# A mixture, attention, mixture kernel: tail folded into the last expert stage, part of the causal mask moved to VectorE, weight rests and residual rows kept in DRAM

## The diff under test

- Tail: `combine_out` goes. The last expert stage gathers rows of a DRAM tensor `both_tok` that holds normalized row and residual row side by side, multiplies by a gate for each slot (brought into the order of the slots by the routing stage's marks product, in three bfloat16 parts), adds the residual and scatters straight to the output; slots without a token are left out by a bounds check.
- Residual rows: x goes to `both_tok` during attention, one sequence at a time, the last one in the second routing stage.
- Weight rests: the first expert stage stores them in DRAM, the second routing stage loads them and no longer computes them.
- Routing, second time: xn has two buffers, and the loops over sequences are unrolled.
- Searches in attention: for a diagonal unit with one head the mask product is left out, and VectorE adds a mask 512 wide and takes the maximum in one operation.
- Expert stages: four buffers for output rows instead of two; in the last one eight for gathered rows.
- One memset of ones goes from GpSimd to VectorE.

```diff
# attention: search
-def seek(nc, k, q, kk, bank, unit):
+def seek(nc, k, q, kk, bank, unit, mask_here=True):
     pieces, keys = unit
+    masked = on_diagonal(unit) and mask_here
     for m, (hd, i, h) in enumerate(pieces):
...
-    hd, i, h = pieces[0]
-    if i // HB == h:
+    if masked:
         out = bank[:, 0:len(pieces) * keys].rearrange("q (m n) -> q m n", n=keys)
         last = nc.tensor.matmul(out[:, :, keys - P:keys], k.ident_bf[:],
...
-                    keep_largest(nc, k, bank, SEARCHES[n]).then_inc(side_used[at.bank], 1)
+                    pieces, keys = SEARCHES[n]
+                    if masked_by_vector(SEARCHES[n]):
+                        hd, i, h = pieces[0]
+                        nc.vector.tensor_tensor_reduce(
+                            bank[:, 0:keys], bank[:, 0:keys], wide_mask[:, HALF - keys:HALF], 1.0, -3e38,
+                            ALU.add, ALU.max, top[:, h, hd, i:i + 1]).then_inc(side_used[at.bank], 1)
+                    else:
+                        keep_largest(nc, k, bank, SEARCHES[n]).then_inc(side_used[at.bank], 1)
...
+        def masked_by_vector(unit):
+
+            return on_diagonal(unit) and len(unit[0]) == 1
# attention: SyncE
+                if G % GROUPS == 0 and G:
+                    for j in range(SEQ_BLOCKS):
+                        projected = place["project", G // GROUPS - 1, j]
+                        sp.wait_ge(side_used[projected.bank], projected.used)
+                    store_x(sp, k, G // GROUPS - 1)
# route, second time
-        xn = sb("xn", [P, SEQ_BLOCKS, D])
+        XN_RING = 1 if first else 2
+        xn_all = sb("xn", [P, XN_RING * SEQ_BLOCKS, D])
...
+                load_rest(0)
+                for b in range(B):
+                    store(b)
+                    for e in range(b + 1, E if b == B - 1 else b + 2):
+                        load_rest(e)
+                store_x(sp, k, B - 1)
+                sp.wait_ge(rest_in, 16 * 2 * E)
+                sp.wait_ge(k.x_stored, 16 * B)
...
-            for n in range(WEIGHT_PARTS):
+            for n in range(WEIGHT_PARTS if first else 0):
                 dve.wait_ge(raw_in[1], E // 2 * WEIGHT_PARTS * 16)
...
+            if not first:
+                for n in range(3):
+                    nc.vector.tensor_tensor(at_gate[:, :, n, :], at_block[:, :, 0, :],
+                                            gate_part[n][:].unsqueeze(2).broadcast_to([P, BLOCKS, SLOT_BLOCKS]),
+                                            ALU.mult)
...
+                if not first:
+                    last = nc.tensor.matmul(slots_ps[:, MARKS:, :], at_row[:, j, :], at_gate[:, j, :, :],
+                                            start=False, stop=(j == BLOCKS - 1), skip_group_check=True)
...
-            with pool.Fori(0, E // 2 - 1) as i:
-                rest_of_weights(i, 0)
-                rest_of_weights(i, 1)
-            rest_of_weights(E // 2 - 1, 0)
+            if first:
+                with pool.Fori(0, E // 2 - 1) as i:
+                    rest_of_weights(i, 0)
+                    rest_of_weights(i, 1)
+                rest_of_weights(E // 2 - 1, 0)
# experts
+            if not last_stage:
+                for e in range(E):
+                    sp.dma_start(k.w1_rest_saved[:, e * KD:(e + 1) * KD, :],
+                                 k.w1_rest[:, e * KD:(e + 1) * KD, :].bitcast(F32)).then_inc(k.rest_saved, 16)
+                    sp.dma_start(k.w2_rest_saved[:, e * KH:(e + 1) * KH, :],
+                                 k.w2_rest[:, e * KH:(e + 1) * KH, :].bitcast(F32)).then_inc(k.rest_saved, 16)
+                sp.wait_ge(k.rest_saved, 16 * 2 * E)
...
+                if last_stage:
+                    nc.gpsimd.indirect_dma_start(
+                        out=k.out_tok, out_offset=where, in_=y_rows[u][:], in_offset=None,
+                        bounds_check=N_TOK - 1, oob_is_err=False).then_inc(y_out[u], 16)
...
+            def finish(j, n, times):
+
+                if not last_stage:
+                    return
+                if not isinstance(j, int) or j >= Y_RING:
+                    dve.wait_ge(y_out[n % Y_RING], 16 * times)
+                dve.wait_ge(y_biased, j + 1)
+                nc.vector.scalar_tensor_tensor(y_rows[n % Y_RING][:], y_part[:], k.slot_gate[:, bass.ds(j, 1)],
+                                               x_rows[n % RING][:, D:2 * D], ALU.mult, ALU.add).then_inc(y_copied, 1)
...
                 for half, units in halves:
                     dve.wait_ge(h_rounded, j * 2 + (half + 1))
                     nc.vector.tensor_tensor(h_rest[u][:, units, :], h_cols[u][:, units, :], h_high[u][:, units, :],
                                             ALU.subtract).then_inc(h_split, 1)
+                if not (isinstance(j, int) and j == 0):
+                    finish(j - 1, (n - 1) % STEP, times)
                 if more:
                     rest_of_x(j + 2, u)
# stages
     mixture(nc, k, 1)
-    combine_out(nc, k)
```

More of the change, by code:

```diff
@@ L178, in route, with xn, later_sequences @@
             b1_rows = sb("b1_rows", [E * KH, P])
-        with ExitStack() as early:
-            raw = [early.enter_context(nc.sbuf_tensor(f"raw{n}_{layer}", [P, PSUM_F32], F32))
-                   for n in range(2 * WEIGHT_PARTS)]
+        if first:
+            with ExitStack() as early:
+                raw = [early.enter_context(nc.sbuf_tensor(f"raw{n}_{layer}", [P, PSUM_F32], F32))
+                       for n in range(2 * WEIGHT_PARTS)]
         at_row = sb("at_row", [P, BLOCKS, P], BF16)
         MARKS = 3
-        at_block = sb("at_block", [P, BLOCKS, MARKS, SLOT_BLOCKS], BF16)
         past = sb("past", [P, SLOT_BLOCKS, E])
+        if first:
+            at_block = sb("at_block", [P, BLOCKS, MARKS, SLOT_BLOCKS], BF16)
+        else:
+            at_block, at_gate = (
+                xn_all[:, u * SEQ_BLOCKS:(u + 1) * SEQ_BLOCKS, :].rearrange("p j d -> p (j d)").bitcast(BF16)
+                [:, 0:BLOCKS * MARKS * SLOT_BLOCKS].rearrange("p (i m s) -> p i m s", m=MARKS, s=SLOT_BLOCKS)
+                for u in range(XN_RING))
+        def xn(b, blocks):
+            at = b % XN_RING * SEQ_BLOCKS if XN_RING > 1 else 0
+            return xn_all[:, at + blocks.start:at + blocks.stop, :]
+        def later_sequences(engine, begin, end, turn):
+            if first:
+                with engine.Fori(begin, end) as b:
+                    turn(b)
+            else:
+                for b in range(begin, end):
+                    turn(b)
         turned = [ps(f"turned{u}", [P, 2, KD, P]) for u in range(2)]
@@ L201, in route @@
         xn_made = sem("xn_made")
-        xn_out = sem("xn_out")
+        xn_out = [sem(f"xn_out{u}") for u in range(XN_RING)]
         turned_made = sem("turned_made")
@@ L217, in route @@
         slots_made = sem("slots_made")
[L218 to L221, removed]
+        b1_made = sem("b1_made") if first else None
+        raw_in = [sem(f"raw_in{u}") for u in range(2)] if first else None
+        rest_in = None if first else sem("rest_in")
+        rounded = sem("rounded") if first else None
+        rest_made = sem("rest_made") if first else None
         PAIRS = SEQ_BLOCKS // 2
@@ L241, in store, with load_rest @@
                     sp.wait_ge(xn_made, b * SEQ_BLOCKS + (h + 1) * HB)
-                    sp.dma_start(k.xn_rows[bass.ds(b * SEQ_BLOCKS + h * HB, HB), :, :].rearrange("i p d -> p i d"),
-                                 xn[:, h * HB:(h + 1) * HB, :]).then_inc(xn_out, 16)
-            if not first:
-                load_weights(0)
[L247 to L253, removed]
+                    rows = k.xn_rows if first else k.both_rows[:, :, 0:D]
+                    sp.dma_start(rows[bass.ds(b * SEQ_BLOCKS + h * HB, HB), :, :].rearrange("i p d -> p i d"),
+                                 xn(b, slice(h * HB, (h + 1) * HB))).then_inc(xn_out[0 if first else b % XN_RING], 16)
+            def load_rest(e):
+                sp.dma_start(k.w1_rest[:, e * KD:(e + 1) * KD, :].bitcast(F32),
+                             k.w1_rest_saved[:, e * KD:(e + 1) * KD, :]).then_inc(rest_in, 16)
+                sp.dma_start(k.w2_rest[:, e * KH:(e + 1) * KH, :].bitcast(F32),
+                             k.w2_rest_saved[:, e * KH:(e + 1) * KH, :]).then_inc(rest_in, 16)
+            if first:
+                store(0)
+                load_weights(0)
+                with sp.Fori(1, B) as b:
+                    store(b)
+                    load_weights(b)
+            else:
+                load_rest(0)
+                for b in range(B):
+                    store(b)
+                    for e in range(b + 1, E if b == B - 1 else b + 2):
[3 more added lines that the diff above has]
+                sp.wait_ge(k.x_stored, 16 * B)
+            for u in range(XN_RING):
+                sp.wait_ge(xn_out[u], 16 * (B // XN_RING) * HALVES)
         @block.scalar
@@ L357, in _, with turn @@
             measure(1)
-            with dve.Fori(1, B - 1) as b:
```

(24 more changed lines are left out.)

185 lines of the change are left out of this document (98 added, 87 removed).

## What the kernel has to compute

```python
# x: (4, 1024, 256); 8 experts, 256 -> 512 -> 256, top 1; 16 heads of 16
def ffn(x, Wr, br, W1, b1, W2, b2):
    tokens = x.reshape(-1, 256)
    probs = softmax(tokens @ Wr + br)
    expert = argmax(probs); max_prob = probs[expert]
    h = relu(einsum('td,edh->teh', tokens, W1) + b1)
    y = einsum('teh,ehd->ted', h, W2) + b2
    return (y[expert] * max_prob).reshape(x.shape)
def attn(x, W_key, W_query, W_value, W_proj):   # causal, 16 heads
    scores = where(causal, q @ k.T * hd ** -0.5, -inf)
    return proj(softmax(scores) @ v)
x = x + 0.5 * ffn(layernorm(x)); x = x + attn(layernorm(x)); x = x + 0.5 * ffn(layernorm(x))
```

## The kernel as it stood

| | us |
|---|---|
| median of 3 runs | 1176.7 (1172.9 to 1177.58) |
| profiled execution, its own time | 1175.48 |
| its span | 1173.8 |
| TensorE busy | 956.7 (82%) |
| VectorE busy | 844.7 (72%) |
| ScalarE busy | 569.0 (48%) |
| GpSimd busy | 405.3 (35%) |
| DMA | 121.56 MB |

### One profiled run, no edit

The page is one execution under the profiler, slowest core; times in us unless marked ns, Lnnn a source line. Parts: engine busy times, 40 slices in busy tenths (PEclk is TensorE's granted clock), DMA queues, the critical chain, the costliest instruction groups (busy, mean ns, idle before and its releaser), DMA issues. The chain is left out here.

```text
span 1173.8 us, 21895 instructions
## 1 busy us (share of the span) xinstructions
PE 956.7 (82%) x6399; PEld 588.4 (50%) x6400; DVE 844.7 (72%) x1925; ACT 569.0 (48%) x993; POOL 405.3 (35%) x558
## 2 busy tenths in 40 slices
PE   4518999918886699999999999999998542999970
PEld 2317998817764234444443444444434321898960
DVE  6795777738898488867886778867850876777754
ACT  3513444415543456665665666655676210444430
POOL 2744555433333122211221222211222382455530
PEclk9658999959999799999998999999999765999995
DMA  8712222233874965522454555422000671222218
GB/s 296 226 52 91 75 74 76 63 116 130 299 234 183 168 84 71 86 46 37 74 73 73 74 73 73 74 43 32 20 20 1 196 234 26 87 72 76 72 54 286
DMA packets 91201, 121.56 MB, mean 104 GB/s; under 512 B 11088, under 2 KB 61296, under 8 KB 90864
## 3 DMA queue, kind: packets, MB, share of 16 engines
q1 hardware_dynamic: 78640, 95.85, 34.7%
q0 software_dynamic: 7488, 20.46, 5.6%
q10 hardware_dynamic: 4992, 4.22, 1.1%
HBM read 76.32 MB, written 43.78 MB: 102 GB/s over the span
## 5 line engine op out<-in xcount | busy, mean ns | idle before, releaser
L855 DVE TENSOR_REDUCE top_scores<-side 128x1 f32<-128x512 f32 (+3 forms) x570 | 350.2, 655 | 99.0 <-PE side L845 73.3
L1436 ACT ACTIVATE p_v<-s_ps 128x1024 f32<-128x1024 f32 (+3 forms) x384 | 301.1, 815 | 170.9 <-PE s_ps L1577 169.2
L839 PE MATMUL side<-k,q 96*128 96x512 bf16 (+2 forms) x720 | 209.5, 332 | 8.7 <-DMA k<-k_parts 7.4
L1577 PE MATMUL s_ps<-q,k 99*128 99x512 bf16 (+3 forms) x768 | 190.0, 330 | 6.9 <-DMA q<-top_rows 3.5
L1559 PE MATMUL sum_ps<-p_v,v 128*32 128x512 f32 (+3 forms) x1536 | 165.6, 503 | 2.0 <-POOL p_v L1388 1.8
L1388 POOL TENSOR_SCALAR_AFFINE_SELECT p_v<-p_v 128x256 f32<-128x256 f32 x256 | 102.5, 406 | 182.9 <-ACT p_v L1436 181.7
L839 PEld LDWEIGHTS side<-k,q 96*128 96x128 bf16 x720 | 63.3, 97 | 161.8 <-issue 98.9
L644 ACT CAST h_high<-h_cols 128x256 fp32r<-128x256 f32 x156 | 63.5, 407 | 128.1 <-DVE h_cols L696 120.1
L612 POOL DMA_INDIRECT y_tok<-y_rows,slot_out x78 | 77.0, 987 | 123.8 <-PE x_cols_ps L744 102.3
L696 DVE TENSOR_SCALAR h_cols<-h_cols_ps,b_t 128x128 f32<-128x128 f32 x312 | 87.9, 344 | 34.2 <-PE h_cols_ps L761 34.2
L1577 PEld LDWEIGHTS s_ps<-q,k 99*128 99x128 bf16 x768 | 66.5, 99 | 62.4 <-ACT p_v L1436 17.3
(11 more groups left out here) (188 smaller groups left out, 1677.5 us busy)
## 6 DMA issues: line engine op xcount, KB each, us to landing
raw<-in_L_ffn_W_dram SPq DMA_DIRECT2D x64, 256.0 KB, 3.6
q<-q_parts SPq DMA_DIRECT2D x96, 128.0 KB, 4.7
k<-k_parts SPq DMA_DIRECT2D x96, 128.0 KB, 7.3
xn_tok<-xn SPq DMA_DIRECT2D x16, 512.0 KB, 4.2
v_rows<-p_v SPq DMA_DIRECT2D x16, 512.0 KB, 7.9
v<-v_rows SPq DMA_DIRECT2D x16, 512.0 KB, 9.0
q_parts<-p_parts SPq DMA_DIRECT2D x8, 768.0 KB, 3.6
k_parts<-p_parts SPq DMA_DIRECT2D x8, 768.0 KB, 4.3
```

The costliest lines, as they stand in the source:

```text
L839: last = nc.tensor.matmul(bank[:, m * keys:(m + 1) * keys], q[0:LANES, hd, i * P:(i + 1) * P], kk[0:LANES, hd, h * HALF:h * HALF + keys], ...
L855: return nc.vector.reduce_max(k.top[:, h, hd:hd + len(pieces), i], bank[:, 0:len(pieces) * keys].rearrange("q (m n) -> q m n", n=keys), AX_X)
L1436: nc.scalar.activation(probs[t % 2][:, p, :, 0:n], s_ps[p][:, :, 0:n], ACT.Exp).then_inc(probs_made[p], 1)
L1577: last = nc.tensor.matmul(s_ps[p][:, a, 0:n], kk[G % GROUPS][:, p * 2 + a, j * P:(j + 1) * P], q[G % GROUPS][:, p * 2 + a, first:first + n ...
```

## Forecast, written ahead of the run

TensorE was taken to bound attention and VectorE the second routing stage, with the tail disappearing. Attention -12, routing -11, tail -28 and added work +5 summed to -46 us, giving 1131 us, 8 in 10 between 1118 and 1147.

## On the chip

The edit saved 3.7% of the run time.

The changed kernel takes 1132.53 us (median of 4 runs, 1131.34 to 1132.91) against 1176.43 us for the kernel before (4 runs): a ratio of 0.9633, 95% interval 0.9615 to 0.9652. The profiled spans are 1130.5 and 1173.8 us, a difference of 43.3 us.

A forecast was written before the change was run, and what follows sets the result against it.

The forecast's parts named there:

- The tail: End of the kernel: the separate tail disappears and the new end lies at or just before the old reload's start, 28 us less.
- The second routing stage: Second routing stage: rests loaded instead of computed and two xn buffers, less added marks and small operations, net 11 us less.
- the selection behind them: Second routing stage, selection after the normalizations: 4 us less with rests loaded and two buffers for xn.
- the four rests on VectorE: Second routing stage: VectorE no longer computes its own four weight rests, 2.5 us less.
- the gate marks with their small operations: Second routing stage: three more mark products of 1.46 us and some ten small operations add 7 us.
- two xn buffers: Second routing stage: counted together with loaded rests for 11 us less there, before the added marks.
- Attention: Attention: dropping 240 mask products from TensorE saves 14 us, of which 12 are counted.
- the estimate that a mask product takes 60 ns: Attention: a mask product listed at 220 ns overlaps others and costs TensorE about 60 ns, 14 us for 240.
- its idle fifth: Attention: VectorE's add with a maximum, if it costs about the same as the reduction, fits in VectorE's idle time.
- The last expert stage: Last expert stage: one more VectorE operation a block, 0.4 us against 0.9 us idle a block; 4 us allowed.
- The stores of the rests: First expert stage: 8 MB of stores beside it, 1 us allowed.
- The feared case: Attention: VectorE's search operation takes twice the reduction, over 1.3 us, and becomes the limit; kernel near 1203 us; slower 0.04.

## Afterwards

### Why the prediction was right in its sum, and where terms of it failed

The forecast was 1131 us, between 1118 and 1147, from a sum of -46 us; measured were 1132.5 us and, between the spans, -43.3 us. The main cause of the gain is the tail: 26.2 of 43.3 us. The other large parts are the second routing stage, -13.3, and attention, -8.2; the first expert stage gave 4.3 back. The tail and the routing stage came within 2.5 us of their terms; the other three were missed by 3 to 4 us each, two one way and one the other, so part of the errors cancelled, and that the sum came within 3 us is in part luck.

- **The tail, forecast -28, measured -26.2.** Right in mechanism. Before, 35.3 us lay between the last scatter and the end: 9.25 us until the results were read back, then loading, multiplying and storing. After, 9.1 us lie there, which is what the scatter alone took until the next stage began. With the separate tail put back into the changed kernel 35.3 us lay there again, and the kernel took 0.9779 of the time before instead of 0.9633. The net worth of the fusion is smaller, 18 us by that trace, because its gate marks cost 6.2 us in the second routing stage and its wider work 1.2 us in the last expert stage. From the reload of the results to the end there were 26.1 us before; the 2 us above that, counted for an end a little ahead of where the reload began, did not come.
- **The second routing stage, forecast -11, measured -13.3.** Right in mechanism, a little small. Until the last logits were there 13.9 us were gained (11 forecast), the selection behind them 3.1 us (4 forecast), the four rests on VectorE gave 2.5 us as forecast, and the gate marks with their small operations cost 6.3 us (7 forecast). The 3.1 us of the selection are VectorE operations that had run beside GpSimd's last subtractions, as one that fell from 1.48 to 0.42 us. In the first part the normalizations gave 10.7 us and two waits for the store of xn, 1.03 and 0.69 us before, were gone. The gain comes mainly from GpSimd being still: with 28 subtractions given back to GpSimd the eight normalizations of a sequence took 10.05 and 10.46 us instead of 2.67, and the stage 80.9 us instead of 64.6, longer than the 77.9 us before. The 16.3 us more are just what the normalizations of three sequences took more, the third half beside GpSimd. The forecast listed two xn buffers beside it as a cause; by those two waits they are worth some 2 us, and a kernel without them was not run. The Trainium skill, page "SBUF — State Buffer", section "Who interferes with whom", has one pair of ports shared by VectorE and GpSimd, held by one of them for a whole instruction, with `tensor_scalar` among the operations that can take it. The trace agrees: 8 normalizations in 10.05 us are 1.26 us each, and GpSimd's 28 subtractions in 35.16 us are 1.26 us each, so they went one by one.
- **Attention, forecast -12, measured -8.2.** About 1 us of the 8.2 is not the change: TensorE's granted clock was at the lower of its two levels for 25.2 us of attention before and 22.4 after. Two steps of the term failed. The first is the estimate that a mask product takes 60 ns of TensorE's own time, 14 us for the 240, of which 12 were counted: at like clock taking them away brought about 10 us, 43 ns each. A TensorE that is done sooner waits more, for a bank behind VectorE's plain reduction 31.5 us instead of 21.3, and 9.2 us for a copy of ScalarE that it had not waited for. The second is that VectorE's new operation, costing about the same as the reduction, would fit in its idle fifth. An idle share is an average; the search runs through three banks, and TensorE waits whenever VectorE frees one late. From start to start the operation takes 514 or 649 ns where the reduction took 465 to 474 or 598, and its result is written by a second instruction, a read of the accumulator of 140 ns. With no mask anywhere the searches took 465.3 us, with the masks on VectorE 467.9 and 468.1 at like clock: about 3 us were paid. Masks on TensorE cost 7.3 to 7.6 us more than on VectorE. The Trainium skill, page "VectorE: DVE Perf Modes", section "Two Vector instructions with no wait between them", counts an operation that also writes out its accumulator as two instructions, the main one and the read; the trace agrees, 224 reads of 140 ns beside 224 operations.
- **The last expert stage, forecast +4, measured +0.1.** The step that failed is the allowance of 4 us for one more VectorE operation a block. VectorE's work rose by 6.9 us in 60 us, and TensorE stayed at 59.9 of 60. Against the kernel with the tail put back the stage was 1.2 us longer, and what lengthened it lay at its ends, 0.7 us until the first, wider gather was in and 0.7 us ahead of the last scatter, where one more operation stands, and not in the blocks: 20 blocks took 70.7 us with the fused tail and 71.0 without. The kernel before had the lower clock in this stage (0.96 against 0.98), so the +0.1 is this price less what the clock gave back, and that it came out near nothing is chance.
- **The stores of the rests, forecast +1, measured +4.3.** The step that failed is the 1 us for 8 MB of stores beside the first expert stage, which was set without a working. They were all issued between 96.7 and 109.5 us and moved at 405 and 416 GB/s with the DMA engines full, while the gathers that feed TensorE had to pass. Gathers of early blocks came late, TensorE's weight loads waited 3.1 us for them, and TensorE fell from 143 to 116 products in 20 us. Without the stores the stage took 158.1 us again, and the kernel 0.9586 of the time before.

The feared case, that VectorE's search operation takes twice the reduction and becomes the limit of attention, did not come: the durations of the two instructions add up to 1.24 to 1.30 times the reduction, but the read overlaps with the next operation, and from start to start it is 1.08 to 1.11 times.

### What to carry to other kernels

A stage at the end that only reads results back, scales and stores them costs whole round trips through DRAM; fold its arithmetic into the producer when that producer has an idle engine, and price what must be prepared upstream for it (here 6 of 26 us). Before moving work to an engine with idle time, look whether another engine waits for its answer through few buffers: where it does (the search banks) part of the saving is paid back, here 3 of 10 us, and where it does not (the last expert stage) the work cost nothing by block. Bulk stores that have a whole stage to drain are better issued bit by bit, behind the gathers that feed the busy engine; that follows from the full DMA engines seen here and was not tried. Before two traces are compared to a few us, set the time that each spent at the lower clock side by side.

### What the runs showed of the hardware that was not expected

- VectorE's add with a maximum on 128x384 and 128x512 float32 from a PSUM bank took 577 and 709 ns, plus 140 ns for a separate read of the accumulator (224 of them in the stretch), to which the waits for the bank are put down. The read overlaps with the next operation: from start to start it was 514 and 649 ns, about 50 ns more than the plain reduction.
- Two traces of the same changed kernel had TensorE's granted clock at its lower level for 10.4 and 21.4 us of the searches, and the searches took 467.9 and 472.0 us, 0.38 us more for each us at that level.
- Beside a GpSimd subtraction of two 128x512 float32 tiles, a VectorE normalization of 128x256 from SBUF went from 0.33 to 1.26 us, the duration of the GpSimd instruction, while VectorE's batch-norm statistics on the same rows kept their 2.70 us for eight.
- 16 stores of 512 KB, issued within 13 us, moved over 400 GB/s with a DMA share of 1.0 and had gathers of 128 KB late enough to stop TensorE, 3.1 us in three waits, though the kernel has four gather buffers in this stage.
